# A two-layer attention and expert kernel on one core: weight loads moved between stages, slot transfers regrouped, routing and softmax steps reordered

**Trace summary.** The page is one execution under the profiler, slowest core; times in us unless marked ns, Lnnn a source line. Parts: engine busy times, 40 slices in busy tenths (PEclk is TensorE's granted clock), DMA queues, the critical chain, the costliest instruction groups (busy, mean ns, idle before and its releaser), DMA issues. The chain is left out here.

```text
span 1923.6 us, 41668 instructions
## 1 busy us (share of the span) xinstructions
PE 1677.3 (87%) x15983; PEld 703.1 (37%) x15983; DVE 1590.5 (83%) x2881; ACT 1428.0 (74%) x2861; POOL 319.8 (17%) x668
## 2 busy tenths in 40 slices
PE   4992888753598999999999999999999999999997
PEld 4552763253496222222222222222222222222224
DVE  3660444758855999999999999999999999999982
ACT  2111546533442799999999999999999999999997
POOL 2273006616210000000000000000000000002221
PEclk9795998857798899999999999999999999999999
DMA  8014112121221001101001010010110101101001
GB/s 264 13 54 122 42 43 57 48 88 43 55 47 42 1 4 16 19 2 19 7 13 18 2 19 10 10 19 1 19 15 5 19 2 18 18 2 29 13 15 53
DMA packets 64294, 61.82 MB, mean 32 GB/s; under 512 B 10752, under 2 KB 52736, under 8 KB 64096
## 3 DMA queue, kind: packets, MB, share of 16 engines
q1 hardware_dynamic: 57952, 46.56, 10.8%
q0 software_dynamic: 6144, 12.60, 2.2%
HBM read 23.21 MB, written 22.94 MB: 24 GB/s over the span
## 5 line engine op out<-in xcount | busy, mean ns | idle before, releaser
L1638 DVE TENSOR_REDUCE at_tops<-bank 128x1 f32<-128x512 f32 x2048 | 1233.1, 678 | 14.6 <-PE bank L1496 9.0
L1597 ACT ACTIVATE experts_then_probs<-bank 128x512 f32<-128x512 f32 x2048 | 1093.5, 600 | 73.3 <-PE bank L1516 52.9
L1516 PE MATMUL bank<-queries,keys 64*128 64x512 bf16 x2048 | 630.8, 383 | 44.4 <-ACT experts_then_probs L1597 38.3
L1496 PE MATMUL bank<-keys,queries 64*128 64x512 bf16 x2048 | 655.8, 388 | 5.1 <-POOL at_shift L1409 4.3
L1532 PE MATMUL bank<-experts_then_probs,values 128*32 128x256 f32 x8192 | 640.8, 390 | 0.0
L1516 PEld LDWEIGHTS bank<-queries,keys 64*128 64x128 bf16 x2048 | 128.4, 93 | 501.8 <-ACT experts_then_probs L1597 413.5
L1532 PEld LDWEIGHTS bank<-experts_then_probs,values 128*32 128x32 f32 x8192 | 167.6, 108 | 309.9 <-ACT experts_then_probs L1597 206.5
L1428 POOL CAST at_shift<-at_neg 128x8 bf16<-128x8 f32 x64 | 14.0, 218 | 1109.5 <-DVE at_neg L1643 1109.5
L1496 PEld LDWEIGHTS bank<-keys,queries 64*128 64x128 bf16 x2048 | 148.7, 93 | 65.9 <-DVE at_tops L1638 50.7
L653 DVE COPY ep_weights<-WB 128x642 f32 x72 | 35.7, 496 | 88.7 <-DVE ep_slots L664 46.5
L1589 ACT ACTIVATE queries<-bank 3x512 bf16<-3x512 bf16 x128 | 75.4, 589 | 32.4 <-PE bank L1506 29.3
(11 more groups left out here) (253 smaller groups left out, 1522.4 us busy)
## 6 DMA issues: line engine op xcount, KB each, us to landing
queries<-operand_parts SPq DMA_DIRECT2D x192, 32.0 KB
keys<-operand_parts SPq DMA_DIRECT2D x192, 32.0 KB
sorted_pairs<-zeros SPq DMA_DIRECT2D x16, 288.0 KB, 3.3
ep_slots<-sorted_pairs SPq DMA_DIRECT2D x6, 768.0 KB, 9.2
made_of_pairs<-ep_slots SPq DMA_DIRECT2D x6, 768.0 KB, 4.1
sorted_tokens<-zeros SPq DMA_DIRECT2D x8, 312.0 KB, 3.4
x<-in_L_attn_x_dram SPq DMA_DIRECT2D x4, 512.0 KB, 6.0
experts_then_probs<-in_L_ffn_W_dram SPq DMA_DIRECT2D x1, 2048.0 KB, 9.2
```

The lines of the kernel that those rows point to most:

```text
L1496: mm = nc.tensor.matmul(bank[:, unit_bank(u) + a % WIDE, :], queries[pair % 2][rows, at:at + P], keys[pair % 2][rows, kb * CHUNK:(kb + 1) ...
L1516: nc.tensor.matmul(bank[:, bank_of("score", n, s), :], keys[pair % 2][rows, at:at + P], queries[pair % 2][rows, c * CHUNK:(c + 1) * CHUNK] ...
L1597: nc.scalar.activation(probs[:, s % PR, :], bank[:, bank_of("score", n, s), :], ACT.Exp).then_inc(p_ready, 1)
L1638: nc.vector.tensor_reduce(tops[:, m % 2, h * TPC + qt, kb // WIDE:kb // WIDE + 1], bank[:, at:at + WIDE, :].rearrange("p b n -> p (b n)"), ...
```

**Timings so far.**

| | us |
|---|---|
| median of three runs | 1927.39 |
| the profiled execution's own time | 1925.29 |
| its span in the trace, first to last instruction | 1923.6 |
| normalisation to the start of keys and routing | 0 to 47.9 |
| keys and routing | 47.9 to 174.5 |
| experts of layer 0 | 174.5 to 297.7 |
| softmax attention | 607.8 to 1903.2 |
| busy: TensorE 1677.3, VectorE 1590.5, ScalarE 1428.0, GpSimd 319.8 | |

**Task.**

```python
xn = _layernorm(x); s = attn(xn); g = silu(ffn(xn)); x = x + s * g
# layer 0: 16 heads of 8, relu random features (64 a head), linear attention;
#          8 experts, top 2 of a softmax router, hidden 256, relu
# layer 1: 16 heads of 8, rms norm and rope on q and k, softmax attention over 2048 keys;
#          8 experts, top 1, hidden 512, gate scaled by the sum over tokens
```

**Patch.** The 17 late loads leave the first stage and are issued by SyncE in keys and routing. There the count moves from u == 2, behind a projection, to u == 1, ahead of unit 1's features; the features of unit 1 are woven into the chain in place of unit 2's, which come after it. `slot_ready` is raised once for each of the two slots, and GpSimd scatters all 32 tiles to their first slots, then all to their second ones. The experts' slots are loaded and stored in eight groups of 4, 8, 12, 12, 12, 12, 8 and 4 tiles. In the softmax attention AHEAD is 16, the negation of a chunk comes after the first reduction of the next chunk, and sums are inverted and multiplied once for each pair of heads (four chunks, 32 elements) instead of once a chunk.

```diff
+        @block.sync                       # keys_and_routing
+        def _(sp):
+            k.load_late_weights(sp)
...
-            pool.wait_ge(slot_ready, 1)
-            for t in range(TILES):
-                for i in range(2):
+            for i in range(2):
+                pool.wait_ge(slot_ready, i + 1)
+                for t in range(TILES):
                     pool.indirect_dma_start(sorted_dram, ...
...
-                if u == 2:
+                if u == 1:
                     pe.wait_ge(hot_ready, 1)
...
             take_values(1)
-            for r in range(4):
-                feature(1, r)
...
-                    feature(2, i if d < 4 else 2 + i)
+                    feature(1, i if d < 4 else 2 + i)
...
-                ins = cp(r0.slot[i][:, :], one[:, :])
-                if i == 0:
-                    step(ins)
-                    settled()
-            ins.then_inc(slot_ready, 1)
+                cp(r0.slot[i][:, :], one[:, :]).then_inc(slot_ready, 1)
+                dve.wait_ge(slot_ready, i + 1)
...
-            for u in range(3, U):
-                if (u % 2 == 0 or u == 3) and u // 2 + 1 < CHUNKS:
+            for u in range(2, U):
+                if u % 2 == 0 and u // 2 + 1 < CHUNKS:
...
-    PER = 12                              # sorted_pairs_of_experts
-    NG = SLOT_TILES0 // PER
+    FROM = (0, 4, 12, 24, 36, 48, 60, 68, SLOT_TILES0)
+    NG = len(FROM) - 1
...
-                sp.wait_ge(y_out, (g + 1) * PER)
+                sp.wait_ge(y_out, FROM[g + 1])
...
-    AHEAD = 20                            # softmax_attention
+    AHEAD = 16
...
+            def normalise_sums(pair):     # on GpSimd, 128x256, once a pair
+                pool.wait_ge(sums_read, QC * (pair + 1))
+                pool.wait_ge(inv_ready, pair + 1)
...
-                if n:
-                    normalise_sums(n - 1)
+                if c == 1 and pair:
+                    normalise_sums(pair - 1)
...
+            def negate(m):
+                if m:
+                    dve.wait_ge(shift_ready, m)
+                dve.wait_ge(m_out, (m + 1) * UNITS)
+                nc.vector.tensor_reduce(neg[:, :], tops[:, m % 2], X_AXIS, ALU.max, negate=True).then_inc(neg_ready, 1)
...
-                if m:
-                    dve.wait_ge(shift_ready, m)
-                dve.wait_ge(m_out, (m + 1) * UNITS)
-                nc.vector.tensor_reduce(neg[:, :], ...
-                if m >= 2:
-                    invert(m - 2)
+                    if u == 0 and m:
+                        negate(m - 1)
+                    if u == 1 and m >= 3 + QC and (m - 3) % QC == 0:
+                        invert((m - 3) // QC - 1)
...
+        def load_late_weights(sp):        # build; was the end of load_weights
             for to, of in late_loads:
                 sp.dma_start(to, of).then_inc(late, 16)
```

More of the change, by code:

```diff
@@ L589, in sorted_pairs_of_experts @@
         H_BANK, Y_BANK, T_BANK = 0, 3, 6
-        dram_tiles = lambda d, g: d[g * PER * P:(g + 1) * PER * P, :].rearrange("(j p) d -> p j d", p=P)
-        group = lambda g: slots[:, g * PER:(g + 1) * PER, :]
+        dram_tiles = lambda d, g: d[FROM[g] * P:FROM[g + 1] * P, :].rearrange("(j p) d -> p j d", p=P)
+        group = lambda g: slots[:, FROM[g]:FROM[g + 1], :]
         W2_AT, B1_AT, B2_AT = HIDDEN0, HIDDEN0 + HB * D, HIDDEN0 + HB * D + HB
@@ L607, in turn @@
             def turn(n):
-                pe.wait_ge(x_in[(n * TPC + TPC - 1) // PER], 16)
+                pe.wait_ge(x_in[next(g for g in range(NG) if FROM[g + 1] > n * TPC)], 16)
                 if n >= 2:
@@ L1367, in softmax_attention @@
         sumsT = sb("sumsT", [P, 2, HALF])
-        inv = sb("inv", [P, 2, 2 * TPC])
-        sums_rows = sb("sums_rows", [P, 2, NSUMS])
+        inv = sb("inv", [P, 2, QC * 2 * TPC])
+        sums_rows = sb("sums_rows", [P, 2, QC * NSUMS])
         (cleared, copy_allowed, v_loaded, m_ready, m_out, neg_ready, shift_step, shift_ready, shiftT_ready, shift_in, s_ready,
@@ L1438, in parts @@
                 nc.gpsimd.tensor_copy(of(2), rest[1]).then_inc(shift_ready, 1)
[L1440 to L1445, removed]
+            def normalise_sums(pair):
+                pool.wait_ge(sums_read, QC * (pair + 1))
+                pool.wait_ge(inv_ready, pair + 1)
+                of = sums_rows[:, pair % 2, :].rearrange("p (t h e) -> p t h e", h=2, e=DK + 1)
+                to = attn[:, :, pair * 2 * DK:(pair + 1) * 2 * DK]
                 nc.gpsimd.tensor_tensor(to.rearrange("p t (h e) -> p t h e", h=2), of[:, :, :, 0:DK],
-                                        bc(inv[:, n % 2, :].rearrange("p (t h) -> p t h", h=2).unsqueeze(3), [P, TPC, 2, DK]), ALU.mult).then_inc(attn_out, 1)
+                                        bc(inv[:, pair % 2, :].rearrange("p (t h) -> p t h", h=2).unsqueeze(3), [P, NK, 2, DK]),
+                                        ALU.mult).then_inc(attn_out, 1)
             pool.wait_ge(cleared, 1)
@@ L1466, in _ @@
                         gather(pool, t)
-            normalise_sums(n)
+            normalise_sums(pair)
         @block.tensor
@@ L1606, in read_sums @@
                 act.wait_ge(turned, n + 1)
-                if n >= 2:
-                    act.wait_ge(attn_out, n - 1)
-                nc.scalar.activation(sums_rows[:, n % 2, :], bank[:, bank_of("sums", n), 0:NSUMS], ACT.Copy).then_inc(sums_read, 1)
+                pair, c = divmod(n, QC)
+                if c == 0 and pair >= 2:
+                    act.wait_ge(attn_out, pair - 1)
+                nc.scalar.activation(sums_rows[:, pair % 2, c * NSUMS:(c + 1) * NSUMS], bank[:, bank_of("sums", n), 0:NSUMS], ACT.Copy).then_inc(sums_read, 1)
             take_shifts(0)
@@ L1625, in _, with invert @@
         def _(dve):
[L1626 to L1631, removed]
+            def invert(pair):
+                dve.wait_ge(sums_read, QC * (pair + 1))
+                if pair >= 2:
+                    dve.wait_ge(attn_out, pair - 1)
+                of = sums_rows[:, pair % 2, :].rearrange("p (t h e) -> p t h e", h=2, e=DK + 1)
+                nc.vector.reciprocal(inv[:, pair % 2, :].rearrange("p (t h) -> p t h", h=2), of[:, :, :, DK]).then_inc(inv_ready, 1)
+            def negate(m):
[3 more added lines that the diff above has]
+                nc.vector.tensor_reduce(neg[:, :], tops[:, m % 2], X_AXIS, ALU.max, negate=True).then_inc(neg_ready, 1)
             for m in range(NCHUNKS):
@@ L1639, in _ @@
                                             bank[:, at:at + WIDE, :].rearrange("p b n -> p (b n)"), X_AXIS, ALU.max).then_inc(m_out, 1)
-                if m:
-                    dve.wait_ge(shift_ready, m)
-                dve.wait_ge(m_out, (m + 1) * UNITS)
-                nc.vector.tensor_reduce(neg[:, :], tops[:, m % 2], X_AXIS, ALU.max, negate=True).then_inc(neg_ready, 1)
-                if m >= 2:
-                    invert(m - 2)
-            for n in range(NCHUNKS - 2, NCHUNKS):
-                invert(n)
+                    if u == 0 and m:
+                        negate(m - 1)
+                    if u == 1 and m >= 3 + QC and (m - 3) % QC == 0:
+                        invert((m - 3) // QC - 1)
+            negate(m)
+            for pair in range(NPAIRS - 1, NPAIRS):
+                invert(pair)
 def finish(k, w, attn, g_rows, r, out_dram):
@@ L1842, in build @@
         k.load_weights = load_weights
+        k.load_late_weights = load_late_weights
         k.wait_weights = lambda eng: eng.wait_ge(early, 16 * len(early_loads))
```

**Effect.** The kernel now needs 1.4% less time.

The changed kernel took 1898.86 us (median of four runs, 1896.96 to 1900.59), the kernel before 1927.12 us (four runs, 1925.10 to 1927.91). The ratio is 0.9855, 95% interval 0.9838 to 0.9872: 28 us faster. The profiled execution took 1897.75 us, with a span of 1896.0.

| stage | before | after | forecast | difference |
|---|---|---|---|---|
| first stage, to TensorE's first projection | 47.94 | 38.57 | -9.4 | -9.4 |
| keys and routing, to the experts' first load | 126.6 | 119.6 | -6.6 | -7.0 |
| experts of layer 0, to TensorE's next stage | 123.3 | 121.1 | -2.7 | -2.2 |
| the four stages between, not touched | 310.0 | 309.6 | 0 | -0.4 |
| softmax attention | 1295.4 | 1286.9 | -8.6 | -8.6 |

The account below looks back on a forecast made before the run. Stages had different limits; in the softmax attention VectorE at 19.68 a chunk, TensorE and ScalarE next at 19.57. Gains 9.4 + 6.6 + 0.9 + 1.8 + 2.4 + 6.7 - 0.5 = 27.3 gave 1900.1 against the median 1927.4; range 1888 to 1908.

Parts of the forecast that it names:

- Late loads: End of the first stage: TensorE's idle 9.81 us before the projections shrinks to a handover of 0.44, gain 9.4 us.
- cover: Keys and routing: the rest of the stage, over 100 us, hides the late loads; without it, up to 13.9 us waiting.
- Count, chain, slots: Keys and routing: count earlier by 6.1, chain wait loses 0.6, first slots give 1.1; gain 6.6 us, between 4 and 8.
- the wait in the chain: Keys and routing: the chain's first feature step may wait for the woven features, 0 to 3 us lost, taken as 0.6.
- Slot groups: Experts of layer 0: smaller first load gains 0.9 us, smaller last store 1.8; additional DMAs cost nothing visible.
- Attention, lead: Softmax attention: with AHEAD 16 first scores come four reductions earlier and the tail shrinks likewise, gain 2.4 us.
- Attention, period: Softmax attention: VectorE falls from 19.68 to 19.49, TensorE and ScalarE limit at 19.57; 0.11 a chunk, 61 chunks, gain 6.7 us.
- Attention, end: Softmax attention's end: the larger last multiplication and reciprocal cost 0 to 1.5 us, taken as 0.5 lost.
- VectorE alone: Rival, softmax attention: VectorE alone sets the chunk, period falls 0.19 to 0.32, time say 1892 us; chance 0.14.
- The period didn't stay: Rival judged, softmax attention: VectorE stays the limit, 0 to 0.03 a chunk gained, time 1905 us; chance 0.14.
- The shifts were not late: Rival judged, softmax attention: shifts come 1.8 us later than reckoned, about 0.8 us a chunk lost, 1956 us; chance 0.04.
- The moved count was paid back: Rival, keys and routing: the work behind the moved count reaches the chain late, full 3 us lost, 1903 us; chance 0.08.

Follow-up runs that it names:

- with both back: The changed kernel with the negation at its old place and a reciprocal a chunk behind it, AHEAD = 16 kept; ratio 0.9901, 8.9 us slower than the changed kernel.

**Why the prediction was right, and where its steps were not.**

The forecast, 1900.1 against a measured 1898.9, came out by the terms that it named, and in part by luck, since their misses cancel: the lead was 0.7 too large and the period 0.7 too small, an earlier mask and the untouched stages gave 0.6 and 0.4 that stand in no term, and the experts gained 0.5 less than forecast.

**Late loads**, 9.4 forecast, 9.4 in the trace, 9.4 when undone: right, cover included.

**Count, chain, slots**, 6.6 forecast, 6.8 from the block's start to the first scatter. The moved count gave 6.06 (8.65 less 2.59; forecast 6.1), the slots 1.1 (as forecast), the wait in the chain took 0.95 (forecast 0.6). A mask 0.6 us earlier, in no step of the sum, made up for that. When undone the edit was worth 4.65 instead of 5.5. Of the difference 0.35 is the wait and 0.46 the way from mask to count, 8.65 before and 8.19 in that run. All of that 0.46 lies in the projection ahead of the count, from its first matmul to the count's (67.42 to 71.45 before, 56.89 to 60.46 in that run). Windows of that projection, before and in that run (columns as in the earlier trace rows):

```profile
68.00:70.00 2.00, 2.00 (x3) 0.67 (x2) 0.00 (x0) 0.47 (x1) 0.00 (x0) 0.50 0.00 0
```

```profile
58.42:60.42 2.00, 2.00 (x11) 1.15 (x10) 0.00 (x0) 1.37 (x2) 0.00 (x0) 1.00 0.00 0
```

Before, the granted clock was 0.50 there, the 1.2 GHz level, after TensorE had waited in turn with work from 58 to 64; in that run it was back at 1.00, the 2.4 GHz level, after unbroken work from 54.4. The forecast took the clock of before as given for the old place as well as the new one.

**Slot groups**: the first load was mis-sized, 0.9 forecast, 1.4 measured (1.1 when undone), since the two small groups together also land sooner than 768 KB. The last store is right, 1.8 forecast, 1.7 measured. The estimate by the Trainium skill, DMA: Bandwidth & Descriptors, section Anatomy of one DMA, was 1.2, from a formula that the section gives for DMAs issued by GpSimd, while SyncE issues this store; the trace gives 1.66. Yet the stage gained 2.2, not 2.7, since 0.9 went between its ends. The step that failed here put the additional DMAs at nothing ("cost nothing that I can see"). The timelines of SyncE and VectorE show what follows a store:

```profile
269.30 0.36 SPq L600 DMA_DIRECT2D made_of_pairs<-ep_slots  x1
...
270.02 0.50 DVE L653 COPY ep_weights<-WB 128x642 f32 x1 [0.75 <-DVE ep_slots L664]
...
272.11 0.50 DVE L653 COPY ep_weights<-WB 128x642 f32 x1 [1.39 <-issue]
```

In the profiles of both kernels one of VectorE's fetches, 2.2 to 3.2 us behind each store but the last, starts late: after 1.4 us of idle time in most cases instead of 0.75. The extra part is mostly put down to "issue", for which the profile shows no cause. Eight groups have two more such stores than six: the one shown cost 0.64, the one near the start 0.24. From the first tile's result to the last it took 107.26 us in the changed kernel and 106.6 to 107.7 in the other runs with eight groups, 106.27 in the kernel before and 106.44 with six groups again.

**Attention, lead**: this step failed in its size. It took 2.4 from four reductions, and "the tail after the last maximum shrinks likewise". The first score did come 2.25 earlier (636.10 less 607.82 before, 614.88 less 588.85 after), but ScalarE's table load of 1.28 us now stands ahead of the first exponential, which gained 1.66. The run with AHEAD = 20 gave 1.76, and the table load put early gave 0.6 more. The tail from the last maximum's reduction to the last exponential did shrink by 2.4 (28.14 to 25.75 us), but that is the same shift of the maxima seen at their end, and no second gain.

**Attention, period**: right in size, 0.10 a chunk for 0.11, but wrong in its reason. It read 19.68 as VectorE's own need. Between two reductions that wait for nothing lie 0.60 us (the group of 23 in the changed kernel: 13.83 less the last one's 0.68, over 22), so that 32 need 19.22 and the group of 19.36 had 0.14 of waiting for TensorE in it. With its pause VectorE needed 19.22 + 0.32, 19.54, less than the 19.59 of TensorE and ScalarE. No engine needed 19.69. What the others waited for was the pause itself. The waits of TensorE's weight loads over the ten chunks from 930 to 1128, in the kernel before, with both back, with the negation back, and in the changed kernel (total us, times, longest):

```profile
PEld bank L1496 <- DVE at_tops L1638: 4.5, 22, 0.4
```

```profile
PEld bank L1497 <- DVE at_tops L1645: 4.1, 20, 0.2
```

```profile
PEld bank L1497 <- DVE at_tops L1646: 2.6, 10, 0.4
```

```profile
PEld bank L1497 <- DVE at_tops L1646: 0.7, 3, 0.2
```

A pause of 0.32 holds TensorE's maxima twice a chunk and costs 0.10, one of 0.21 holds them once and costs 0.02, one of 0.01 costs nothing. That is why neither the negation nor the reciprocals, undone alone, gave the period back, and both together did. The period also gained a second way that the forecast didn't have: before, four chunks were 0.2 to 0.36 us longer than the others, and with both back two of them are 0.36 longer, at the same chunks as in the kernel before. After, all chunks but the first lie between 19.58 and 19.59 (forecast 19.58). From first to last exponential the gain was 7.4 for the 6.7 forecast, 1.3 of it from those four chunks. Why they were longer is not shown; slack on VectorE alone doesn't rule such a chunk out, since the run with the turned sums two steps earlier has one of 20.42.

**Attention, end**: 0.5 lost, as forecast (6.83 less 6.34), and taken back where the reciprocals were made once a chunk.

**The rivals.** VectorE alone didn't set the chunk: it waits for TensorE in each. The period didn't stay: the late negation adds 0.09 us between two reductions (1002.11 to 1002.20), so that the pause came from waiting for the reduction's increment. The Trainium skill, VectorE: DVE Perf Modes, section The DRAIN you can't avoid, says that the next operation does not start until the pipe is empty, and also that "A next op that is not held starts earlier". By the first sentence alone the pause would have come at the new place too; the trace agrees with the second: the negation starts 0.6 us after the start of a reduction that takes 0.68. The shifts were not late; the slack was reckoned at 0.5 and measured at 0.50. The moved count was paid back by 1 us of the 3 feared.

**What to carry to other kernels.**

Where two chains share a few buffers, the period need not be the larger of their needs: a single pause longer than the buffers cover lengthens it (here a pause of 0.32 us by 0.10), though VectorE had time to spare, and splitting it, or moving it into the stream of the engine's work, was worth as much here as all but removing it. Undo edits in pairs before saying that one of them did nothing. And when work is put early, look at what stood idle behind it: here a table load, and an order written out on another engine, took a part or all of it.

**What the runs showed that was not expected.**

- The four stages from the experts' end to the attention's start, the same code in all, took between 308.7 and 311.4 us in the profiled executions, and the finish 20.3 to 21.3. A difference of 3 us between two kernels can come from there alone, and stage by stage the traces told terms of 0.5 us apart.
- ScalarE's first exponential loads a table for 1.28 us in the attention; the copies ahead of it did not. An exponential of one column ahead of the wait moved it out of the way.
- 64 indirect scatters take the same 80.4 to 81.0 us whether a tile's two slots follow each other or lie 32 scatters apart.
- With AHEAD = 12, a wait of 2.35 us on TensorE made the usual chunk only 1.38 longer.
